# Per-row rotation factors in an eight-batch expert FFN with LayerNorm and pairwise rotation

### What does this kernel compute?

```python
h = gelu(einsum('bsh,bhi->bsi', x, Wi[e]) + bi[e][:, None, :])
o = einsum('bsi,bih->bsh', h, Wo[e]) + bo[e][:, None, :]
r = o + x
mu, var = mean(r), mean(square(r - mu))            # over the last axis
y = (r - mu) * rsqrt(var + 1e-12) * gamma[e] + beta[e]
x0, x1, x2, x3 = (y.reshape(B, S, H // 4, 4)[..., i] for i in range(4))
out = stack([x0 * ct + x1 * st, -x0 * st + x1 * ct,
             x2 * cp + x3 * sp, -x2 * sp + x3 * cp], -1)
```

### What was edited?

The scaled copies of gamma and beta go. ScalarE now copies gamma (`gain`), scales beta by the cosines (`beta_cosine`, two operations on half the columns each) and copies the batch's six factors (cosines, sines, negated sines) to `trig_now`; the `sines` step makes negated sines too. GpSimd multiplies these six by each row's reciprocal deviation (`factors`). VectorE scales a row once by gamma, multiplies by the cosine factor onto the shift (two operations), and adds the neighbour times the sine factor into the result (`turn`, four operations on a quarter of the columns each). For the last batch's own rows `close_row` turns the row first, with plain cosine and sine, and multiplies by the reciprocal deviation last. Three things move: from the second batch on, the first pair's seeding copy stands ahead of the high-part copy of the tile before it; in the last batch the row steps behind tile 10 move, the second half of row 2 to tile 8, and row 3's scaling and rotation into the closing section; the tables are made in one piece behind tile 14.

```diff
@@ SyncE
-                            sp.wait_ge(tables_scaled, 2 * b)
+                            sp.wait_ge(tables_ready, b)
@@ ScalarE
+            def seed_lower(b, t):
+                act.wait_ge(hidden_ready, TILES * b + t)
+                act.wait_ge(first_summed, nth(b, t))
+                act.copy(h_bank[:, LOWER, 0:HALF], h_bank[:, upper(t), 0:HALF]).then_inc(seeded, 1)
             def pair(b, e, t, former, last):
-                act.wait_ge(first_summed, n)
-                act.copy(h_bank[:, LOWER, 0:HALF], h_bank[:, upper(t), 0:HALF]).then_inc(seeded, 1)
+                if is_first(b) or t > LAG:
+                    seed_lower(b, t)
...
-                if not last and t >= TILES - RING:
-                    scale_tables(b, (cosines if t == TILES - RING else sines_,))
+                if not last and t == TILES - LAG:
+                    make_tables(b)
...
-                for to, factor in factors:
-                    for a in range(2):
-                        op = act.activation(of_angle(to[:], a), of_angle(param[:], a), ACT.Copy,
-                                            scale=factor[:, bass.ds(2 * b + a, 1)])
-                    op.then_inc(tables_scaled, 1)
+                act.copy(gain[:], param[:, 0, :])
+                for a in range(2):
+                    act.activation(of_angle(beta_cosine[:], a), of_angle(param[:, 1, :], a), ACT.Copy,
+                                   scale=trig[:, bass.ds(b, 1), a])
+                act.copy(trig_now[:], trig[:, bass.ds(b, 1), :].rearrange("p b f -> p (b f)")) \
+                    .then_inc(tables_scaled, 1)
@@ ScalarE, batch
-                    activate(b, e, t)
+                    gelu(b, e, t)
+                    if not is_first(b) and t == LAG - 1:
+                        seed_lower(b, LAG)
+                    high_h(b, t)
@@ ScalarE, last batch
                     activate(b, e, t)
-                    scale_tables(b, (cosines,))
                     activate(b, e, t + 1)
-                    scale_tables(b, (sines_,))
+                    make_tables(b)
@@ VectorE
             def scale_rows(b, s):
-                for to, gain in ((direct, by_cosine), (crossed, by_sine)):
-                    op = dve.scalar_tensor_tensor(out=to[:], in0=rows[:, s, :], scalar=minus_mean[:, s:s + 1],
-                                                  in1=gain[:, 0, :], op0=ALU.add, op1=ALU.mult)
-                op.then_inc(scaled, 1)
+                dve.scalar_tensor_tensor(out=direct[:], in0=rows[:, s, :], scalar=minus_mean[:, s:s + 1],
+                                         in1=gain[:], op0=ALU.add, op1=ALU.mult).then_inc(scaled, 1)
+
+            def turn(to, row, onto, factor):
+                for a in range(2):
+                    for i in range(2):
+                        f = (2 if i == 0 else 4) + a
+                        op = dve.scalar_tensor_tensor(out=of_angle(to, a, i), in0=of_angle(row, a, 1 - i),
+                                                      scalar=factor[:, f:f + 1], in1=of_angle(onto, a, i),
+                                                      op0=ALU.mult, op1=ALU.add)
+                return op
 
             def rotate_rows(b, s):
                 n = SB * b + s + 1
                 dve.wait_ge(scaled, n)
-                for i, sign in enumerate((ALU.add, ALU.subtract)):
-                    op = dve.tensor_tensor(pairs(direct[:])[:, :, i], pairs(direct[:])[:, :, i],
-                                           pairs(crossed[:])[:, :, 1 - i], sign)
+                dve.wait_ge(factors_ready, n)
+                for a in range(2):
+                    op = dve.scalar_tensor_tensor(out=of_angle(crossed[:], a), in0=of_angle(direct[:], a),
+                                                  scalar=factors[:, s, a:a + 1], in1=of_angle(shift[:], a),
+                                                  op0=ALU.mult, op1=ALU.add)
                 op.then_inc(rotated, 1)
                 dve.wait_ge(rotated, n)
+                dve.wait_ge(result_free, b + 1)
+                turn(result[:, s, :], direct[:], crossed[:], factors[:, s, :]).then_inc(normalized, 1)
+
+            def close_row(b, s):
+                n = SB * b + s + 1
+                dve.wait_ge(scaled, n)
+                for a in range(2):
+                    op = dve.tensor_scalar(of_angle(crossed[:], a), of_angle(direct[:], a), trig_now[:, a:a + 1],
+                                           None, ALU.mult)
+                op.then_inc(rotated, 1)
+                dve.wait_ge(rotated, n)
+                turn(turned_row[:], direct[:], crossed[:], trig_now).then_inc(row_turned, 1)
+                dve.wait_ge(row_turned, s + 1)
                 dve.wait_ge(rstd_ready, n)
                 dve.wait_ge(result_free, b + 1)
-                dve.scalar_tensor_tensor(out=result[:, s, :], in0=direct[:], scalar=rstd[:, s:s + 1],
+                dve.scalar_tensor_tensor(out=result[:, s, :], in0=turned_row[:], scalar=rstd[:, s:s + 1],
                                          in1=shift[:], op0=ALU.mult, op1=ALU.add).then_inc(normalized, 1)
@@ VectorE, batch
                 late = {2: ((scale_rows, 0),), 4: ((rotate_rows, 0), (scale_rows, 1)), 6: ((rotate_rows, 1),),
                         8: ((scale_rows, 2),), 10: ((rotate_rows, 2), (scale_rows, 3)), 12: ((rotate_rows, 3),)}
+                if last:
+                    late = {**late, 8: ((scale_rows, 2), (rotate_rows, 2)), 10: ()}
...
                 if last:
                     t = TILES - RING
                     low_w(b, t + 1)
-                    rotate_rows(former, SB - 1)
                     low_w(b, t + 2)
+                    scale_rows(former, SB - 1)
                     low_h(b, t)
                     low_w(b, t + 3)
+                    rotate_rows(former, SB - 1)
                     low_h(b, t + 1)
...
-                rotate_rows(b, s)
+                close_row(b, s)
@@ GpSimd, make_rstd
+                pool.wait_ge(rstd_ready, n)
+                pool.wait_ge(tables_scaled, b + 1)
+                pool.tensor_tensor(factors[:, s, :], trig_now[:], rstd[:, s:s + 1].to_broadcast([P, 6]),
+                                   ALU.mult).then_inc(factors_ready, 1)
```

More of the change, by code:

```diff
@@ L79, in build @@
         rstd = sb("rstd", [P, SB], F32)
-        by_cosine = sb("by_cosine", [P, 2, H], F32)
-        by_sine = sb("by_sine", [P, 2, H], F32)
+        gain = sb("gain", [P, H], F32)
+        beta_cosine = sb("beta_cosine", [P, H], F32)
+        trig = sb("trig", [P, BATCHES, 6], F32)
+        trig_now = sb("trig_now", [P, 6], F32)
+        factors = sb("factors", [P, SB, 6], F32)
+        turned_row = sb("turned_row", [P, H], F32)
         shift = sb("shift", [P, H], F32)
@@ L94, in build @@
         to_cos = sb("to_cos", [P, BATCHES * 2], F32)
-        sine = sb("sine", [P, BATCHES * 2], F32)
-        cosine = sb("cosine", [P, BATCHES * 2], F32)
         h_bank = ctx.enter_context(nc.psum_tensor("h_bank", [P, RING, S], F32))
@@ L149, in build @@
         scaled = sem("scaled")
+        factors_ready = sem("factors_ready")
         rotated = sem("rotated")
+        row_turned = sem("row_turned")
         normalized = sem("normalized")
@@ L226, in used_part, with of_angle @@
             return slice(WI // 2 if in_pair(b, t) and t % 2 else 0, TILE_W)
-        def pairs(ap):
-            return ap.rearrange("p (j two) -> p j two", two=2)
+        def of_angle(ap, a, i=slice(0, 2)):
+            return ap.rearrange("p (j a two) -> p j a two", a=2, two=2)[:, :, a, i]
         block = ctx.enter_context(nc.Block())
@@ L516, in high_w, with gelu @@
                 act.copy(high[:, part], w_raw[:, t % RING, part]).then_inc(w_high_ready, 1)
-            def activate(b, e, t):
-                _, (high, _) = splits(b, t)
+            def gelu(b, e, t):
                 slot = t % RING
@@ L525, in activate, with high_h @@
                                bias=bias[:, bass.ds(TILES * e + t, 1)]).then_inc(hidden_ready, 1)
+            def high_h(b, t):
+                _, (high, _) = splits(b, t)
                 act.wait_ge(hidden_ready, TILES * b + t + 1)
-                act.copy(high, hidden[:, slot, :]).then_inc(h_high_ready, 1)
+                act.copy(high, hidden[:, t % RING, :]).then_inc(h_high_ready, 1)
+            def activate(b, e, t):
+                gelu(b, e, t)
[4 more added lines that the diff above has]
+                act.copy(h_bank[:, LOWER, 0:HALF], h_bank[:, upper(t), 0:HALF]).then_inc(seeded, 1)
             def high_ahead(b, t):
@@ L589, in sines, with by_batch, make_tables @@
                 act.wait_ge(angles_ready, 1)
-                act.activation(sine[:], turned[:, 3, :], ACT.Sin)
-                act.activation(cosine[:], to_cos[:], ACT.Sin).then_inc(trig_ready, 1)
-            def scale_tables(b, factors):
+                def by_batch(ap):
+                    return ap.rearrange("p (b a) -> p b a", a=2)
+                act.activation(trig[:, :, 2:4], by_batch(turned[:, 3, :]), ACT.Sin)
```

(19 more changed lines are left out.)

### What does the profiler show before the change?

How to read it: one execution, slowest core, us unless ns; L and a number is a source line. 1 busy time by engine, 2 the same in 40 slices (tenths; PEclk the granted TensorE clock), 3 DMA queues, 4 the chain that set the end, 5 groups by cost and what they waited for, 6 DMA issues and landing times.

```text
span 699.1 us, 12585 instructions
## 1 busy us (share of the span) xinstructions
PE 686.3 (98%) x4037; PEld 605.7 (87%) x4037; DVE 580.2 (83%) x973; ACT 465.3 (67%) x752; POOL 78.2 (11%) x132
## 2 busy tenths in 40 slices
PE   8999999999999999999999999999999999999996
PEld 5889888998898988998889988889888899889874
DVE  5877598887988879888898888988889888888667
ACT  6776867658666677656777567675677666776561
POOL 0100003200040000400014000130001300013002
PEclk9999999999999999999999999999999999999999
DMA  7853245624457344573436535464344743356301
GB/s 227 291 152 118 91 150 212 172 101 147 146 191 179 102 139 149 200 190 105 137 131 205 173 105 173 146 173 159 129 165 168 161 151 105 116 191 174 108 31 60
DMA packets 37001, 105.23 MB, mean 151 GB/s; under 512 B 4082, under 2 KB 6258, under 8 KB 35954
## 3 DMA queue, kind: packets, MB, share of 16 engines
q1 hardware_dynamic: 32082, 96.03, 39.8%
q0 software_dynamic: 4608, 8.39, 7.7%
q10 hardware_dynamic: 288, 0.52, 0.2%
HBM read 96.54 MB, written 8.39 MB: 150 GB/s over the span
## 4 chain that ended last, share of the span: by engine, by line
PE 91%; ACT 2%; DVE 2%; issue 1%; DMA 1%; SPq 1%; POOL 1%; POOLq 0%; ACTq 0%; DVEq 0%
PE row_bank L326 16%; PE row_bank L327 16%; PE row_bank L328 16%; PE h_bank L347 13%; PE h_bank L348 12%; PE h_bank L349 12%; PE h_bank L326 3%; PE h_bank L328 2%; PE h_bank L327 2%; ACT hidden L524 1%; DMA w_raw<-weights_dram 1%; DVE result L797 1%; DVE w_low L698 1%; ACT squares L553 0%; DVE rows L768 0%
## 5 line engine op out<-in xcount | busy, mean ns | idle before, releaser
L326 PE MATMUL row_bank<-w_high,h_high 128*128 128x512 f32 x504 | 197.3, 392 | 0.0
L327 PE MATMUL row_bank<-w_low,h_high 128*128 128x512 f32 x504 | 197.2, 391 | 0.0
L328 PE MATMUL row_bank<-w_high,h_low 128*128 128x512 f32 x504 | 196.1, 389 | 0.0
L698 DVE TENSOR_TENSOR w_low<-w_raw,w_high 128x1024 fp32r<-128x1024 f32 x122 | 135.0, 1107 | 33.3 <-ACT w_high L516 32.5
L516 ACT CAST w_high<-w_raw 128x1024 fp32r<-128x1024 f32 x122 | 116.6, 956 | 12.6 <-PE row_bank L328 12.5
L524 ACT ACTIVATE hidden<-h_bank,bias 128x512 f32<-128x512 f32 x128 | 87.8, 686 | 40.9 <-DVE h_bank L754 22.9
L328 PEld LDWEIGHTS row_bank<-w_high,h_low 128*128 128x128 f32 x504 | 94.7, 188 | 20.5
L326 PEld LDWEIGHTS row_bank<-w_high,h_high 128*128 128x128 f32 x504 | 94.9, 188 | 16.6
L327 PEld LDWEIGHTS row_bank<-w_low,h_high 128*128 128x128 f32 x504 | 94.9, 188 | 15.7
L704 DVE TENSOR_TENSOR h_low<-hidden,h_high 128x512 fp32r<-128x512 f32 x126 | 87.0, 691 | 19.9 <-ACT h_high L527 19.3
L347 PE MATMUL h_bank<-t_high,s_high 128*128 128x256 f32 x318 | 90.9, 286 | 0.5 <-DVE s_low L724 0.2
(11 more groups left out here) (126 smaller groups left out, 1250.9 us busy)
## 6 DMA issues: line engine op xcount, KB each, us to landing
w_raw<-weights_dram SPq DMA_DIRECT2D x124, 512.0 KB, 3.3
x_residual<-x_rows_dram SPq DMA_DIRECT2D x8, 1024.0 KB, 5.3
x_residual<-params_dram POOLq DMA_DIRECT2D x32, 256.0 KB, 6.8
out_dram<-result SPq DMA_DIRECT2D x32, 256.0 KB, 3.9
x_raw<-xT_dram SPq DMA_DIRECT2D x30, 256.0 KB, 4.1
param<-params_dram SPq DMA_DIRECT2D x8, 512.0 KB, 6.0
w_raw<-weights_dram SPq DMA_DIRECT2D x7, 256.0 KB, 5.0
x_raw<-xT_dram ACTq DMA_DIRECT2D x2, 256.0 KB, 3.4
```

The lines of the kernel that those rows point to most:

```text
L326: pe.matmul(bank, s_high, m_high, start=first, stop=False)
L327: pe.matmul(bank, s_high, m_low, start=False, stop=False)
L328: return pe.matmul(bank, s_low, m_high, start=False, stop=last)
L698: dve.tensor_tensor(low[:, part], w_raw[:, t % RING, part], as_f32(high[:, part]), ALU.subtract).then_inc(w_split, 1)
```

### How long did it take before?

| | before |
| --- | --- |
| median of 3 runs | 703.27 us (701.62 to 704.02) |
| the profiled execution, its own time | 700.8 us |
| its span | 699.1 us |
| TensorE matmuls (PE) busy | 686.3 us, 98% |
| VectorE (DVE) busy | 580.2 us, 83% |
| ScalarE (ACT) busy | 465.3 us, 67% |
| GpSimd (POOL) busy | 78.2 us, 11% |
| mean granted TensorE clock | 0.998 of full speed |

### What happened to the run time?

Change in run time: +0.35%.

The changed kernel took 704.39 us (median of 8 runs, 703.5 to 706.84) against 701.94 us before (8 runs of the same session). The ratio is 1.0035, with a 95% interval of 1.0018 to 1.0051: slower by about 2.5 us (1.3 to 3.6), where 3.3 us less had been forecast.

What follows compares the result with a forecast made beforehand. The prediction took TensorE, busy for 98% of the span, to bound the kernel. It summed 2.5 + 1.0 - 0.2 = 3.3 us off 703.27 to 700.0 us, between 698.0 and 702.9.

Steps and rivals of the forecast that it cites:

- The stalls taken away: Start of batches 1 to 7 and last batch: TensorE's waits for seeding copy and weights shrink, gaining 2.5 and 1.0 us.
- the price of a turn: Last row at the end: fewer full and half operations, more on quarters, 0.1 to 0.4 us more, counted as 0.2.
- off the path: VectorE's saving in the other 28 row groups, the shorter tables and GpSimd's small products count nothing.
- strongest way to a slower kernel: Strided operations or one-piece tables delay VectorE's splits; TensorE stalls 0.8 us in seven batches, 705.5 us; slower: 0.08.

Runs made afterwards that it cites:

- the two moves alone: Kernel before with only the first pair's seeding copy ahead of the high-part copy and the last batch's row steps shifted; 698.92 us, ratio 0.9962.

### Why was the prediction wrong?

**The main cause.** VectorE turns shift and rows by four operations on every fourth column, and each takes 441 to 453 ns, so a turn lasts about 1.5 us where the old addition of pairs took 0.76. Two places on the path pay for that, the shift between two batches and the closing rows. With the same four operations on contiguous columns the changed kernel took 698.96 us (ratio 0.9961) instead of 704.39 (1.0035), 5.2 us less. That is level with the two moves alone, put into the kernel before (698.92 us, 0.9962). So the step of four columns turned the 2.7 us that the moves had gained into a loss of 2.5 us.

**The stalls taken away: right, and even too small.** The forecast was that TensorE's wait for the seeding copy (ScalarE's copy of a partial sum that TensorE goes on adding to) at the start of seven batches would go (2.5 us), and a wait in the last batch (1.0 us). Both went. With the two moves alone, and the copy's waits as they had been in the pairs that were not moved, the kernel took 696.54 us, ratio 0.9932: 4.8 us gained. By the starts of its matmuls 0.45 to 0.54 us of it came at each of the seven places, 3.3 us in all, and 1.2 us in the last batch.

**The step that failed first: the price of a turn.** The last row was to pay 0.1 to 0.4 us, counted as 0.2, because an operation on a quarter of the columns "took 292 ns alone, less when overlapped". What took 292 ns was a plain subtraction of contiguous columns. The new operation reads and writes every fourth column and takes a factor from memory: 346 ns on contiguous columns, 441 to 453 as it stands. And it is not the last row alone that pays: a closing row went from 4.07 us, TensorE's pace, to 4.57 us of VectorE's own, so all four rows add up and the tail, from the first closing row to the last result, grew by 2.1 us (16.3 to 18.4). With the closing rows turned by two operations on every second column a row took 4.08 us and the changed kernel 2.0 us less (ratio 1.0006 instead of 1.0035).

The Trainium skill, "SBUF — State Buffer", section "SBUF: two separate sides", says that it takes at least two accesses to the same line of 16 bytes to run at full bandwidth, and that an access which crosses to a new line pays a penalty. The trace agrees in kind: on every second float (two to a line) the old addition took 419 ns for 256 columns, as long as the weight sums of 256 contiguous columns (418 to 425); on every fourth (one to a line) the new operation took 451 ns for 128, against 346 contiguous. That the lines are the reason is what the Trainium skill says; the runs show only the times.

**The step that failed second: "off the path".** VectorE's work in the body was counted at nothing, as TensorE is busy for 98% of the span. But from the shift into the first pair of the next batch VectorE is busy for 12.13 of 12.20 us already before. The shift, which the sum did not price at all, grew from 0.67 to 1.45 us there, and by the starts of the matmuls in the two traces TensorE lost 0.2 us at the start of the first pair of each of these batches and 0.4 at the start of the second. The first is made up again at the seeding copy; the second stays, and is nearly what the moved copy had just won (0.46). With the shift alone made by two operations the changed kernel took 2.6 us less (ratio 0.9998 instead of 1.0035). The prediction had named this as its strongest way to a slower kernel (short strided operations, or the tables made in one piece, hold up VectorE's splits, 0.8 us a batch), and gave a slower kernel 8 in 100: the mechanism was the real one, by the strided operations and not by the tables, though it left out the closing rows. VectorE's lack of idle time in that stretch, which the trace before shows, would have raised its chance. Nor did VectorE save anything on the rows of the other batches: a row's operations rose from 3.09 us (749 + 746 + 2 x 419 + 752 ns) to 3.51 (748 + 2 x 479 + 4 x 451).

**What the sum did not hold: one more wait.** The helper for the seeding copy waits for two semaphores in every pair, where one wait stood. The added one is already met in the pairs whose copy stands where it stood, yet the copy starts 0.05 us later, and TensorE goes on only behind it, in 46 pairs: at most 0.05 x 46 = 2.3 us. Dropping that wait made the moves alone 2.1 us faster (ratio 0.9962 to 0.9932) and the changed kernel 1.4 us faster (1.0035 to 1.0015).

**The account.** -2.7 (moves, with the second wait in them) + 5.2 (step of four columns) = +2.5 us, as measured. The other parts of the change, the tables in one piece and GpSimd's small products, show no cost beside these, to within about 1.3 us. By the single runs the sum is -4.8 (moves) + 2.1 (second wait) + 2.6 (shift) + 2.0 (closing rows) = +1.9 us; each term has an interval of 1 to 1.5 us to either side, so the 0.6 us left over is not shown to be anything. The longer row steps in the middle of a batch were not tried by themselves, but no cost of theirs shows in the traces: with the short shift and the long row steps TensorE needed 651.86 us from its matmul at 13.63 us to the first one behind the place of the last batch's wait (665.49), and with the moves alone 652.06 us for the same matmuls (13.82 to 665.88). These are single profiles, and two kernels whose bodies are the same differ there by 1 us (655.58 us in the changed kernel, 656.60 with only its closing rows altered). The profiled execution before took 700.8 us, 1.1 us under its kernel's median, and that is in the main why the spans of the two profiles, 3.8 us apart, overstate the difference.

### What carries over to other kernels?

Price a new operation from a row with the same step between elements and the same kind of operands, not from one with the same count. Before calling an engine's work off the path, take a window over the stretch in which it stands: an engine that is busy for 83% of the span can have next to no idle time there (here 12.13 of 12.20 us), and then every tenth of a microsecond counts. On a copy that the bounding engine waits for in every iteration, leave out waits that an earlier wait of the same stream already implies.

### What did the runs show of the hardware?

- VectorE, float32, `scalar_tensor_tensor` with a factor for each partition, 128 columns: 346 ns contiguous, 451 ns with a step of four columns. On 256 columns: about 480 ns, both with a step of two and in pairs of neighbours. `tensor_scalar` on 256 columns in pairs took 352 ns.
- A plain subtraction of 128 contiguous columns took 292 ns, 54 ns less than the operation with a factor. The Trainium skill, "VectorE: DVE Perf Modes", section "The TRN2 errata — SBUF-src ops pay a fixed extra latency per instruction", gives (N + 151) / 0.96 ns for a float32 add of two tensors of N columns, and says that it holds at 512 and 2048. For 128 that is an estimate of 291 ns, which agrees with the subtraction; it is 55 ns short of the operation with a factor, for which it is not given.
- A second semaphore wait that is already met delayed ScalarE's next operation by 0.05 us: the seeding copy starts 0.96 to 0.97 us behind the pair's first matmul with it and 0.91 to 0.92 without, in nearly every pair of the traces. It made the kernel with the moves alone 2.1 us slower (ratio 0.9962 instead of 0.9932); by the starts of the matmuls behind the first 14 us it is 1.4 us.
